# Four stacked attention layers on one core: where layer 0 takes its next input, and how many of the first score maxima are float32

### What is the reference?

```python
x: (4, 256, 32, 32) float32
# layer 0: one head, 32-wide queries and keys, batch norm over the whole batch
q, k, v = Wq @ x + bq, Wk @ x + bk, Wv @ x + bv          # x as (b, c, n), n = 1024
attn = softmax(einsum('bki,bkj->bij', q, k), axis=-1)
x = batch_norm(gamma * einsum('bcj,bij->bci', v, attn) + x) * bn_w + bn_b
# layer 1: group norm, one head of width 256, projection, residual
# layers 2 and 3: group norm (32 groups), eight heads of width 32, for each head
weight = softmax(einsum('bct,bcs->bts', q * scale, k * scale), axis=-1)
a = einsum('bts,bcs->bct', weight, v)
x = base + proj_w @ a + proj_b       # base: the normalised input (2) or the input (3)
```

### What was edited?

In layer 0, ScalarE's copy of the next batch's two input tiles into XH is done one tile after row tile 4 and one after row tile 6, and VectorE's subtraction into XL one tile after row tile 5 and one after row tile 7; before, both engines did both tiles after row tile 4. GpSimd shifts batch b (1 and up) behind the normalisation of row tile 3 of batch b itself, not in the batch before. At the begin of the eight-head layers four maximum units, not eight, are float32 products; the other four of that head use the stack, and the stacks of the first group fill in the order 0, 1, 2, 3.

```diff
--- before.py
+++ after.py
@@ -442,8 +442,8 @@
                                 e.tensor_copy(MV[:, :, :].rearrange("p t k -> p (t k)"),
                                               psD[:, index[u] % 2, 0:2 * CT]).then_inc(unit_low, 1)
 
-                            def input_low(b):
-                                for t in range(CT):
+                            def input_low(b, tiles=range(CT)):
+                                for t in tiles:
                                     e.wait_ge(xh_done, CT * b + t + 1)
                                     if L1:
                                         e.wait_ge(xn_done, CT * b + t + 1)
@@ -571,8 +571,8 @@
                                         norm_statistics(e, X[:, 0]).then_inc(mean_done, 1)
                                     if L1 and i == 6 and not more:
                                         next_group_means()
-                                    if not L1 and i == 4 and more:
-                                        input_low(b + 1)
+                                    if not L1 and i in (5, 7) and more:
+                                        input_low(b + 1, (i // 2 - 2,))
                                     if more and i == (5 if L1 else 1) and (L1 or b):
                                         for k in range(min(2, NQK)):
                                             low(k, b + 1)
@@ -588,8 +588,8 @@
 
                         @block.scalar
                         def _(e):
-                            def input_high(b):
-                                for t in range(CT):
+                            def input_high(b, tiles=range(CT)):
+                                for t in tiles:
                                     if b and t == 0:
                                         e.wait_ge(unit_full, index["v", 1, b - 1] + 1)
                                     if L1 and b == 0:
@@ -670,8 +670,10 @@
                                     if i == 3:
                                         values_high(0, b)
                                         values_high(1, b)
-                                    if more and i == 4:
+                                    if L1 and more and i == 4:
                                         input_high(b + 1)
+                                    if not L1 and more and i in (4, 6):
+                                        input_high(b + 1, (i // 2 - 2,))
                                     if more and i == (5 if L1 else 1) and (L1 or b):
                                         for k in range(min(2, NQK)):
                                             high(k, b + 1)
@@ -753,8 +755,8 @@
                                         norm(0, b + 1)
                                     if L1 and more and i == 4:
                                         input_low(b + 1)
-                                    if not L1 and more and i == 5:
-                                        shift(b + 1)
+                                    if not L1 and b and i == 2:
+                                        shift(b)
                                     if not L1 and not more and i in (4, 5):
                                         next_weights(i - 4)
                                     if L1 and not more and i == 4:
@@ -1060,12 +1062,12 @@
                         elif u in "ame":
                             q, tile, h = i // NT, i // 2 % (NT // 2), i % 2
                             group = p if u == "a" else g
-                            if P is None and q == 0:
+                            if P is None and i < NT // 2:
                                 e.wait_ge(act_free, 4)
                                 e.matmul(full, A[0:CH, 1, tile * PART:(tile + 1) * PART], A[0:CH, 0, h * HALF:(h + 1) * HALF],
                                          start=True, stop=True).then_inc(d_full, 1)
                                 return
-                            if u == "m" and i % NT == 0:
+                            if u == "m" and i % NT == (NT // 2 if P is None and q == 0 else 0):
                                 stacks_filled(e, G, [q])
                             mm = e.matmul(full, QS[0:STACK, group, int(u in "ae"), q, tile * PART:(tile + 1) * PART],
                                           KS[0:STACK, group, h, q, :], start=True, stop=True)
@@ -1353,7 +1355,7 @@
                         g = G % 2
                         e.wait_ge(low_done, 2 * (G + 1))
                         wait(e, st_full, STEPS * (G - 1))
-                        for q in (1, 2, 3, 0) if G == 0 else range(QUADH):
+                        for q in range(QUADH):
                             rows = slice(CH * q, CH * (q + 1))
                             for r in range(3):
                                 dst = slice(CH * r, CH * (r + 1))
```

### What does the profiler show before the change?

The page is one execution under the profiler, slowest core; times in us unless marked ns, Lnnn a source line. Parts: engine busy times, 40 slices in busy tenths (PEclk is TensorE's granted clock), DMA queues, the critical chain, the costliest instruction groups (busy, mean ns, idle before and its releaser), DMA issues.

```text
span 1609.3 us, 21730 instructions
## 1 busy us (share of the span) xinstructions
PE 1538.1 (96%) x8246; PEld 987.4 (61%) x8246; DVE 1039.3 (65%) x1658; ACT 866.3 (54%) x1440; POOL 974.5 (61%) x388
## 2 busy tenths in 40 slices
PE   5899979999999899999999999999999999999998
PEld 2777868888887555555555556555555556555542
DVE  3666655454553677777776776777777677777651
ACT  3544414343433366656657657656665665756663
POOL 1222302221213288788798698977878879869883
PEclk7999989999999799999999999999999999999999
DMA  5000000000001503031230330303303123042000
GB/s 190 1 20 20 1 1 1 0 1 0 20 1 40 118 14 79 1 79 34 46 79 1 79 72 28 79 12 69 80 1 80 30 76 79 1 106 65 15 27 27
DMA packets 36392, 67.53 MB, mean 42 GB/s; under 512 B 5760, under 2 KB 7872, under 8 KB 36288
## 3 DMA queue, kind: packets, MB, share of 16 engines
q1 hardware_dynamic: 36144, 65.74, 16.9%
q10 hardware_dynamic: 144, 0.39, 0.1%
HBM read 8.15 MB, written 4.19 MB: 8 GB/s over the span
## 4 chain that ended last, share of the span: by engine, by line
PE 60%; POOL 3%; DVE 3%; issue 1%; SPq 1%; ACT 1%; DMA 0%; DVEq 0%; ACTq 0%; POOLq 0%
PE psO L992 14%; PE psD L1070 13%; PE psD L89 12%; PE psA L1101 10%; PE psD L1004 5%; PE psO L1101 5%; POOL PA L1328 3%; DVE BNS L1152 1%; PE psD L1065 1%; SPq L1362 0%; DVE sums_turned L1131 0%; ACT PR L1287 0%; DVE A L1135 0%; DVE A L1137 0%; POOL KQ L1312 0%
## 5 line engine op out<-in xcount | busy, mean ns | idle before, releaser
L1152 DVE TENSOR_REDUCE BNS<-psD 128x1 f32<-128x512 f32 x1024 | 638.6, 681 | 207.1 <-PE psD L1070 201.7
L1328 POOL TENSOR_TENSOR PA<-PA,PR 128x2048 f32<-128x2048 f32 x126 | 578.5, 4592 | 33.4 <-ACT PR L1287 18.6
L1287 ACT ACTIVATE PR<-psA 128x512 f32<-128x512 f32 x688 | 392.3, 603 | 226.2 <-PE psA L1101 203.4
L1070 PE MATMUL psD<-STK 96*128 96x512 f32 x1016 | 409.0, 407 | 3.8 <-ACT KQ L1247 1.9
L1101 PE MATMUL psA<-STK 97*128 97x512 f32 x688 | 290.1, 424 | 3.9 <-DMA STK<-MROW 2.3
L1287 ACT ACTIVATE PR<-psO 128x512 f32<-128x512 f32 x336 | 202.3, 602 | 159.8 <-PE psO L1101 159.6
L705 POOL TENSOR_SCALAR P<-P,RS 128x1024 f32<-128x1024 f32 x64 | 72.0, 1125 | 330.6 <-DVE RS L413 330.6
L992 PE MATMUL psO<-PR,V 128*32 128x512 f32 x2048 | 246.6, 598 | 5.8 <-DVE A L1137 5.6
L1070 PEld LDWEIGHTS psD<-STK 96*128 96x128 f32 x1016 | 195.5, 193 | 56.1 <-DVE BNS L1152 15.9
L1328 POOL TENSOR_TENSOR PA<-PR 128x2048 f32<-128x2048 f32 x32 | 146.8, 4587 | 99.9 <-ACT PR L1287 99.9
L1101 PEld LDWEIGHTS psA<-STK 97*128 97x128 f32 x688 | 130.4, 190 | 111.1 <-issue 58.0
(11 more groups left out here) (159 smaller groups left out, 1951.8 us busy)
## 6 DMA issues: line engine op xcount, KB each, us to landing
STK<-KQ SPq DMA_DIRECT2D x128, 256.0 KB, 3.8
STK<-KQ SPq DMA_DIRECT2D x128, 128.0 KB, 3.7
X<-x SPq DMA_DIRECT2D x4, 1024.0 KB, 7.3
out<-X SPq DMA_DIRECT2D x3, 1024.0 KB, 6.4
XN<-w SPq DMA_DIRECT2D x2, 768.0 KB, 6.5
KH<-KL SPq DMA_DIRECT2D x8, 128.0 KB, 2.8
QH<-KL SPq DMA_DIRECT2D x6, 128.0 KB, 2.4
KQ<-w SPq DMA_DIRECT2D x1, 768.0 KB, 4.3
```

Source lines behind the costliest of these rows:

```text
L1070: mm = e.matmul(full, QS[0:STACK, group, int(u in "ae"), q, tile * PART:(tile + 1) * PART], KS[0:STACK, group, h, q, :], start=True, stop= ...
L1152: top = e.tensor_reduce(MXH[:, h, q, tile:tile + 1], full, AX.X, ALU.max)
L1287: e.activation(PR[:, J % 4, (s % QUADH) * HALF:(s % QUADH + 1) * HALF], score_bank(s, p), ACT.Exp, scale=scale).then_inc(exp_done, 1)
L1328: e.tensor_tensor(PA[:, :], PR[:, (J - 1) % 4, :] if j == 1 else PA[:, :], PR[:, J % 4, :], ALU.add).then_inc(sum_done, 1)
```

### How long did it take before?

| | us |
|---|---|
| time, median of 3 (lowest, highest) | 1615.72 (1610.88, 1616.22) |
| the profiled execution, its own time | 1611.06 |
| its span | 1609.3 |
| PE busy | 1538.1 (96%) |
| DVE busy | 1039.3 (65%) |
| ACT busy | 866.3 (54%) |
| POOL busy | 974.5 (61%) |
| mean granted TensorE clock | 0.977 |

### Did it help?

Run time stayed within half a per cent, down by 0.3%.

The changed kernel takes 1608.7 us, median of 15 (1604.75 to 1610.23), beside 1613.5 us (1610.88 to 1617.14) for the kernel before in the same runs. The ratio is 0.997, with a 95% interval of 0.9962 to 0.9979: about 4.8 us faster. The profiled execution took 1608.55 us with a span of 1606.7 us.

A forecast was written before the change was run, and what follows sets the result against it. TensorE was taken to bound layer 0, with short waits for VectorE, and the stacks' DMAs the eight-head begin. Gains of 2.8 us in layer 0 and 1.1 us at the begin made 3.9 us: 1611.8 us, range 1606.5 to 1616.5 us.

The forecast's parts named there:

- The waits taken away: Layer 0, behind the taking of the next input: about 6.3 us of 6.9 us of TensorE waits go with halves.
- What comes back at the batch boundaries: Layer 0: VectorE's second half, 1.2 us, delays the next batch's second row maximum three times, plus 3.5 us.
- The size of layer 0: Layer 0 as a whole was to gain about 2.8 us.
- The clock that may come back: Layer 0, slow transposes of 1.94 us after the third batch's wait: lost clock may return, 1 to 2 us.
- The shift: GpSimd's shift in layer 0: off the path in either place, as GpSimd idles through the values.
- The begin: Begin of the eight-head layers: four float32 units end 6.5 us earlier; stack DMAs leave a gain of 1.1 us.
- the arrival of the second head's stack: Begin of the eight-head layers: head 1's stack lands near 525.5 us, so head 1 starts then, not at 526.6 us.
- The slower side: TensorE idle at 520 to 525 us keeps clock low, boundary delay exceeds 1.2 us: about 1621 us; slower, chance 0.07.

### Why was the prediction right, and which of its terms were off?

**The sum.** Forecast were 3.9 us less than before, in a range of 1606.5 to 1616.5 us; measured were 1608.7 us, 4.8 us less than the kernel before beside it (ratio 0.997, 0.9962 to 0.9979). The forecast of 1611.8 us counted from 1615.72 us, a median of three executions; over fifteen the kernel before took 1613.5 us, so the time came out 3.1 us under the forecast, and 2.2 us of that are this starting point. By the forecast 2.8 us came from layer 0 and 1.1 us from the begin of the eight-head layers. With layer 0's part alone the kernel took 1607.25 us, ratio 0.9967 (0.9955 to 0.9978); with the begin's part alone 1612.78 us, ratio 1.0005 (0.9996 to 1.0015). So the main cause of the gain is layer 0, all of it within the measurement: VectorE no longer does both tiles of the next input ahead of the low part that TensorE waits for. That the total came within 1 us was luck in part, as one term was too small and the other too large.

**The waits taken away: right.** TensorE waited 1.95, 2.45 and 2.46 us for the low part of a transposed tile, because VectorE did both input tiles, 2.36 us, ahead of it. With the first half behind that low part the waits are none, 0.21 and 0.21 us, 6.4 us less; forecast were 6.3.

**What comes back at the batch boundaries: right.** The second half, 1.22 us on VectorE, was forecast to hold up the next batch's second row maximum and with it TensorE. The wait there went from 0.53 to 1.67 us, and the lead (by how much the same instruction starts earlier than in the kernel before) shrank by 1.13 to 1.14 us at each of the three boundaries, 3.4 us; forecast were 3.5. Putting the second half behind that row maximum, with no other change, brought the wait back to 0.51 us and the kernel to 1603.14 us, ratio 0.9946 (0.993 to 0.9962).

**The size of layer 0: too small, by the clock.** Net 2.8 us were forecast and the two traces show 4.49 us; the waits alone give 3.0 us, 6.4 less 3.4. The clock that may come back stood in the forecast as a possibility of 1 to 2 us, for the range and not in the sum; that is the term that was mis-sized. Before, the third long wait was followed by transposes of 1.94 us at half the clock (granted 0.52 from 154 to 157.5 us), and the lead gained around it is 3.42 us where the wait shrank by 2.25 us. This 1.2 us is no chance of one trace: the transposes there took 1.94 us in all three traces with the input taken in one piece (the kernel before, the begin alone, the shift alone), and 1.06 or 1.07 us in all five with the input in halves, where 3.42 to 3.45 us of lead are gained. The rest of the 4.49 us is 0.3 us in the first batch, and that part differs from trace to trace: two other kernels with the same layer 0 (one with the begin as before, one with no float32 unit) show 3.57 and 3.58 us for the layer, their first batches 1.3 us up to tile 6 where the changed kernel's gives 2.2 us. The clock comes back there at different times: from 45 to 47 us its granted mean is 0.67 and 0.68 in those two, 1.00 in the changed kernel and in the kernel before. At the entry to layer 1 another 0.8 us come, likewise in a stretch with a low clock; in the four other traces with the input in halves it is 0.3 to 1.3 us.

The granted clock in the 8 us in which layer 1 starts up is 0.71 in the kernel before:

```profile
228.00:236.00 8.00, 8.00 (x27) 6.29 (x27) 4.76 (x6) 1.86 (x2) 0.00 (x0) 0.71 0.01 2
```

and 0.88 in the changed kernel, the same stretch counted from the same work:

```profile
224.00:232.00 8.00, 8.00 (x32) 6.31 (x31) 5.56 (x7) 2.24 (x2) 0.00 (x0) 0.88 0.01 2
```

**The shift: right.** It was said to be off the path in either place. Moved alone, the kernel took 1611.02 us, ratio 0.9999 (0.9989 to 1.001), and TensorE's waits stayed at 1.95, 2.45 and 2.44 us.

**The begin: the limit was right, the gain was not there.** The forecast had four float32 units end 6.5 us earlier, the DMAs that fill the stacks bound what follows, and 1.1 us remain. The bound is shown: the first stack unit starts 8.5 us and the second head's 12.6 us behind the first float32 unit, whether the four float32 units take 3.79 or 5.60 us, and with no float32 unit at all the second head starts 13.0 us behind the same point, at 1607.78 us for the kernel (ratio 0.9977, 0.9967 to 0.9987). The step that failed is the arrival of the second head's stack: it was put at 525.5 us, 11.2 us behind the first float32 unit, and measured are 12.6 us. With eight float32 units the second head started 12.3 us behind that point, so the new begin starts it no earlier, by 0.3 us even later.

From the first float32 unit to the transposition of the maxima the changed kernel needs 0.64 us less in the two traces, and that goes with the clock. This is the stretch in seven traces, each with its mean granted clock over it:

| begin | us, granted clock |
|---|---|
| eight float32 units | 32.61, 0.63; 32.57, 0.63; 32.58, 0.63; 30.89, 0.67 |
| four float32 units | 32.74, 0.64; 31.97, 0.68; 31.91, 0.68 |

At about the same clock the new begin is 0.1 to 1.1 us longer. The medians lean the same way in all three comparisons, each well within its interval: ratio 0.9970 with the new begin and 0.9967 (0.9955 to 0.9978) without it; 1.0005 (0.9996 to 1.0015) with it alone; and, with the second half moved, 0.9946 (0.993 to 0.9962) with it and 0.9939 (0.9926 to 0.9953) without it. So the new begin shows no gain here, and a cost of up to 1 us is not excluded.

**The slower side.** The forecast's strongest way to a slower kernel was that new idle time in the begin keeps the clock low through the projections and first scores. Something of that kind is in the changed kernel's trace, a granted clock of 0.50 from 545 to 550 us and of 0.66 from 590 to 595 us, and 2.65 us of lead go there. But the new begin isn't needed for it: with the old begin a clock of 0.50 stands in one trace as well, at 575 to 580 us, and costs 3.7 us, while the kernel with the new begin alone shows neither loss. Such a loss stands in three of the four traces with four or no float32 units and in one of the four with eight, which is too few to say whether the new begin makes it more frequent; by the medians that would be worth 1 us or so. The Trainium skill, "TensorE: Matmul & The Clock Gate", section "Part 1: The HAM clock gate (the "warmup" mystery)", says that the default state of the clock is the throttled one and that activity lifts it. The trace agrees where layer 1 starts up after idle time, at 0.53 of full speed from 222 to 228 us in the kernel before, with TensorE busy for 1.22 of 6 us:

```profile
222.00:228.00 6.00, 1.22 (x3) 1.05 (x4) 3.84 (x13) 1.24 (x1) 1.65 (x1) 0.53 0.00 0
```

It does not agree from 520 to 526 us of the same trace, where TensorE is busy for 6.00 of 6.00 us and the clock is at 0.50; there the measurement decides.

### What carries over to other kernels?

Work with slack, put ahead of an instruction that another engine waits for, cost nearly its full length here (1.14 of 1.22 us); look for the idle time of its engine in the timeline, and put the work right ahead of that wait. Here one position (behind a row maximum, ahead of a wait of 1.27 us for another engine) was worth another 3.4 us by the traces, beside the 3.6 to 4.5 us that the layer's change had given in them. Before shortening the work that covers a transfer, find when the transfer lands: 8.6 us of float32 matmuls taken away turned into 6.8 us of waiting for DMA and 2.1 us of other matmuls.

### What did the runs show of the hardware?

The granted clock fell while TensorE was busy all the time. The kernel before, in the float32 units of 32 rows (windows):

```profile
514.00:520.00 6.00, 6.00 (x12) 2.75 (x13) 4.56 (x8) 1.57 (x2) 0.00 (x0) 0.66 0.26 59
520.00:526.00 6.00, 6.00 (x8) 1.99 (x6) 2.64 (x4) 0.00 (x0) 0.00 (x0) 0.50 0.95 218
```

TensorE is busy for 6.00 of 6.00 us in both; the clock falls in the first (0.66 on the mean) and is at 0.50, the 1.2 GHz level, in the second. The same eight units took 10.73, 12.34, 12.41 and 12.43 us in four traces whose program is the same there.

Dips of the clock move from trace to trace in stretches where the kernels are alike, and take 1 to 4 us. The spread within one kernel goes with them. In the 38 executions of the kernel before that ran beside the experiments, the five with a mean granted clock of 0.979 took 1608.26 to 1610.40 us, the six with 0.978 took 1611.11 to 1611.54 us, the five with 0.977 took 1611.30 to 1612.30 us, the twenty with 0.976 or 0.975 took 1611.79 to 1615.28 us, and the two with 0.974 took 1615.34 and 1616.46 us: about 1 us for each 0.001, by an estimate from these times. What sets the places of the dips is open.
